# A vision retention block: half of the k copies of group 1 on GpSimd, a semaphore for each chunk of a loop turn, the early statistics chain in PSUM, and a TensorE loop without a fixed head slot

### What is the reference?

```python
def _L0_conv_ref(x, decay_h, decay_w, qkv_w, qkv_b, proj_w, proj_b, ln1_g, ln1_b, ln2_g, ln2_b, ffn_w1, ffn_b1, ffn_w2, ffn_b2, gamma):
    def retention(q, k, v, decay_h, decay_w, num_heads):      # 8 heads of 32 channels
        ...
        qk_h = jnp.einsum('bnhwc,bnHwc->bnhHw', q, k)
        qk_h = qk_h * decay_h[None, :, :, :, None]
        out_h = jnp.einsum('bnhHw,bnHwc->bnhwc', qk_h, v)
        qk_w = jnp.einsum('bnhwc,bnhWc->bnhwW', q, k)
        qk_w = qk_w * decay_w[None, :, None, :, :]
        out_w = jnp.einsum('bnhwW,bnhWc->bnhwc', qk_w, v)
        out = (out_h + out_w) * 0.5
        return out.transpose(0, 2, 3, 1, 4).reshape(B, H, W, C)
    residual = x
    h = layer_norm(x, ln1_g, ln1_b)
    qkv = h @ qkv_w + qkv_b
    q, k, v = jnp.split(qkv, 3, axis=-1)
    h = retention(q, k, v, decay_h, decay_w, HEADS)
    h = h @ proj_w + proj_b
    x = residual + h * gamma
    residual = x
    h = layer_norm(x, ln2_g, ln2_b)
    h = jax.nn.gelu(h @ ffn_w1 + ffn_b1, approximate=False) @ ffn_w2 + ffn_b2
    return residual + h
```

### What was edited?

In group 1 the copy of k of the odd chunks goes to GpSimd. The two counters of copies (one for each engine) become eight: one for each of the four chunks of a turn, for q and for k; the waits in `scores` that the loop had taken over are gone. The chain for the first layer norm of the next image, where it runs in the last stage of the one before, keeps its variance and its root in PSUM (`chain_ahead`), in the form of the second chain, which is one instruction longer than `chain_first`. `chain_first` stays in the first stage.

```diff
-    COPIES = {i: (ON_POOL, ON_ACT) for i in range(FIRST_COL, LAST_PASS)}
+    COPIES = {i: (ON_POOL, ON_POOL if i >= 2 * CHUNKS and i % 2 else ON_ACT) for i in range(FIRST_COL, LAST_PASS)}
...
-        copied = {ON_ACT: sem("act_copied"), ON_POOL: sem("pool_copied")}
+        q_copied, k_copied = [sem(f"q_copied{u}") for u in range(VBUF)], [sem(f"k_copied{u}") for u in range(VBUF)]
...
-                        pool.tensor_copy(by_line(cols[:, i % 2, j]), lines((q_img, k_img)[j], i)).then_inc(copied[ON_POOL], 1)
+                        pool.tensor_copy(by_line(cols[:, i % 2, j]), lines((q_img, k_img)[j], i)).then_inc((q_copied, k_copied)[j][i % VBUF], 1)
...
-                for engine in (ON_POOL, ON_ACT):
-                    pe.wait_ge(copied[engine], b * (LAST_PASS - FIRST_COL) + 4 * four + (j + 1 - FIRST_COL))
+                turn = b * ((LAST_PASS - FIRST_COL) // VBUF) + four + (1 - FIRST_COL // VBUF)
+                pe.wait_ge(q_copied[j], turn)
+                pe.wait_ge(k_copied[j], turn)
...
-                with nc.Fori(FIRST_COL // VBUF, LAST_PASS // VBUF, engines=bass.OrderedEngineSet([mybir.EngineType.PE]),
-                             head_slot={mybir.EngineType.PE: 0}) as four:
+                with pe.Fori(FIRST_COL // VBUF, LAST_PASS // VBUF) as four:
...
-                                       ACT.Copy).then_inc(copied[ON_ACT], 1)
+                                       ACT.Copy).then_inc((q_copied, k_copied)[j][i % VBUF], 1)
...
+            def chain_in_bank(mv, rstd, shift, tiles, step, steps_before, done):
+
+                ve, y = bank[7][:, CH:CH + tiles], bank[7][:, CH + 2 * T:CH + 2 * T + tiles]
+                nh, t = neg_half[:, 0:tiles], newton[:, 0:tiles]
+                dve.tensor_scalar(ve, mv[:, 0:tiles, 1], EPS, None, ALU.add).then_inc(step, 1)
+                dve.wait_ge(step, steps_before + 1)
+                dve.tensor_scalar(y.bitcast(I32), ve.bitcast(I32), -0.5, RSQRT_SEED,
+                                  ALU.mult, ALU.add).then_inc(step, 1)
+                dve.tensor_scalar(nh, ve, -0.5, None, ALU.mult).then_inc(step, 1)
+                n = 3
+                for _ in range(NEWTON_STEPS):
+                    for op in (lambda: dve.tensor_tensor(t, y, nh, ALU.mult),
+                               lambda: dve.tensor_tensor(t, y, t, ALU.mult),
+                               lambda: dve.scalar_tensor_tensor(out=y, in0=t, scalar=1.5, in1=y,
+                                                                op0=ALU.add, op1=ALU.mult)):
+                        dve.wait_ge(step, steps_before + n)
+                        op().then_inc(step, 1)
+                        n += 1
+                dve.wait_ge(step, steps_before + n)
+                dve.tensor_copy(rstd[:, 0:tiles], y).then_inc(root_taken, 1)
+                dve.scalar_tensor_tensor(out=shift[:, 0:tiles], in0=mv[:, 0:tiles, 0], scalar=-1.0, in1=y,
+                                         op0=ALU.mult, op1=ALU.mult).then_inc(done, 1)
...
+                chain_in_bank(mv2[:, s % 2], rstd2[:, s % 2], shift2[:, s % 2], T, chain2_step, n * CHAIN2, shift2_done)
+
+            def chain_ahead(b, p):
+
+                n, tiles = b * PAIRS1 + p, len(pair_strips(p)) * T
+                dve.wait_ge(mv1_done, tiles1(b, p))
+                chain_in_bank(mv1[:, p % 2], rstd1[:, p % 2], shift1[:, p % 2], tiles, chain1_step, n * CHAIN1, shift1_done)
...
                 if more and s in (STRIPS - 2, STRIPS + 1):
-                    chain_first(b + 1, (s - (STRIPS - 2)) // 3)
+                    chain_ahead(b + 1, (s - (STRIPS - 2)) // 3)
```

More of the change, by code:

```diff
@@ L180, in build @@
         t_bank, rot, o_one = bank[0], bank[1:3], bank[3]
-        var_eps2, root2 = bank[7][:, CH:CH + T], bank[7][:, CH + T:CH + 2 * T]
         w_in, dw_in = sem("w_in"), sem("dw_in")
@@ L346, in build @@
         raw_qk_bias, raw_up_bias = staging(P, 2 * KC), staging(P, KF)
-        def copies_to(b, i, engine):
-            return b * sum(who.count(engine) for who in COPIES.values()) \
-                + sum(who.count(engine) for e, who in COPIES.items() if e <= i)
         def columns_free(eng, b, i):
@@ L589, in scores @@
                 q, k = lines(q_img, i), lines(k_img, i)
[L590 to L593, removed]
                 for l in range(LINES):
@@ L961, in chain_second @@
             def chain_second(b, s):
                 n = strip_no(b, s)
-                mv, rstd, shift = mv2[:, s % 2], rstd2[:, s % 2], shift2[:, s % 2]
-                nh, t, y = neg_half[:, 0:T], newton[:, 0:T], root2
                 dve.wait_ge(mv2_done, (n + 1) * T)
[L967 to L984, removed]
+                chain_in_bank(mv2[:, s % 2], rstd2[:, s % 2], shift2[:, s % 2], T, chain2_step, n * CHAIN2, shift2_done)
[3 more added lines that the diff above has]
+                chain_in_bank(mv1[:, p % 2], rstd1[:, p % 2], shift1[:, p % 2], tiles, chain1_step, n * CHAIN1, shift1_done)
```

### What does the profiler show before the change?

How to read it: one execution, slowest core, us unless ns; L and a number is a source line. 1 busy time by engine, 2 the same in 40 slices (tenths; PEclk the granted TensorE clock), 3 DMA queues, 4 the chain that set the end, 5 groups by cost and what they waited for, 6 DMA issues and landing times.

```text
span 3698.0 us, 144930 instructions
## 1 busy us (share of the span) xinstructions
PE 3526.4 (95%) x61812; PEld 3341.9 (90%) x61812; DVE 2602.4 (70%) x7799; ACT 2149.7 (58%) x4170; POOL 1777.0 (48%) x1518
## 2 busy tenths in 40 slices
PE   7989999899998999989999899998999989999899
PEld 7979999799997999979998799987999879998799
DVE  5687666776668766686666866668666686666865
ACT  4565665556556566565665656656565565655655
POOL 0067820678106781067810677106770167702677
PEclk9999999899999999999999999999999999999999
DMA  3332223322233223332233322333223332233321
GB/s 106 102 102 76 78 87 101 93 76 78 87 100 101 72 78 89 99 101 71 75 96 97 96 76 73 97 97 95 76 70 100 100 93 77 67 111 96 92 75 55
DMA packets 408940, 324.62 MB, mean 88 GB/s; under 512 B 27776, under 2 KB 387456, under 8 KB 408448
## 3 DMA queue, kind: packets, MB, share of 16 engines
q1 hardware_dynamic: 408448, 317.71, 29.4%
HBM read 212.75 MB, written 104.86 MB: 86 GB/s over the span
## 4 chain that ended last, share of the span: by engine, by line
PE 84%; DVE 10%; issue 2%; ACT 2%; SPq 0%; DMA 0%; POOL 0%; ACTq 0%; DVEq 0%; POOLq 0%
PE ps L573 45%; PE ps L711 16%; DVE probs L1012 5%; PE ps L597 5%; PE ps L609 5%; PE ps L638 5%; PE ps L565 5%; PE ps L626 4%; ACT img L820 2%; DVE bn L930 1%; DVE img L1042 1%; DVE rstd L952 0%; DVE newton L951 0%; ACT cols L826 0%; DVE ps L976 0%
## 5 line engine op out<-in xcount | busy, mean ns | idle before, releaser
L1012 DVE TENSOR_TENSOR probs<-ps,decay 80x800 f32<-80x800 f32 (+2 forms) x1024 | 960.0, 977 | 144.4 <-PE ps L626 82.1
L491 POOL COPY cols<-img 128x400 f32<-128x400 f32 x256 | 229.1, 899 | 1366.6 <-PE ps L573 1180.9
L524 POOL TENSOR_TENSOR act_t<-img,act_t 128x512 fp32r<-128x512 f32 x400 | 518.6, 1296 | 426.6 <-ACT act_t L899 408.8
L895 ACT ACTIVATE img<-ps,up_bias 128x256 f32<-128x256 f32 x800 | 332.3, 466 | 640.2 <-PE ps L573 639.8
L573 PE MATMUL ps<-h_t,w_qkv 128*128 128x256 f32 x4608 | 627.1, 288 | 2.2 <-DVE shared L1021 0.2
L711 PE MATMUL ps<-w_down,act_t 128*128 128x256 f32 x4800 | 623.2, 286 | 4.3 <-POOL act_t L524 4.3
L573 PE MATMUL ps<-h_t,w_up 128*128 128x256 f32 x4800 | 621.8, 287 | 1.7 <-DVE h_t L1001 1.7
L573 PEld LDWEIGHTS ps<-h_t,w_up 128*128 128x128 f32 x4800 | 602.2, 196 | 2.9 <-DVE h_t L1001 2.8
L711 PEld LDWEIGHTS ps<-w_down,act_t 128*128 128x128 f32 x4800 | 586.2, 191 | 13.8 <-ACT img L895 4.9
L573 PEld LDWEIGHTS ps<-h_t,w_qkv 128*128 128x128 f32 x4608 | 569.5, 190 | 14.6 <-issue 5.0
L834 ACT ACTIVATE img<-ps,qk_bias 128x256 f32<-128x256 f32 x800 | 333.9, 468 | 295.4 <-PE ps L573 295.4
(11 more groups left out here) (81 smaller groups left out, 5265.6 us busy)
## 6 DMA issues: line engine op xcount, KB each, us to landing
v_own<-v_rows SPq DMA_DIRECT2D x432, 200.0 KB, 2.8
img<-in_x SPq DMA_DIRECT2D x232, 256.0 KB, 2.8
v_rows<-shared SPq DMA_DIRECT2D x400, 128.0 KB, 2.2
out<-img SPq DMA_DIRECT2D x200, 256.0 KB, 2.2
shared<-in_x SPq DMA_DIRECT2D x168, 256.0 KB, 3.0
shared<-v_rows SPq DMA_DIRECT2D x80, 200.0 KB, 2.5
img<-in_L_conv_ffn_w SPq DMA_DIRECT2D x2, 512.0 KB, 8.1
img<-in_L_conv_qkv_w SPq DMA_DIRECT2D x1, 768.0 KB, 6.1
```

The costliest lines, as they stand in the source:

```text
L491: pool.tensor_copy(by_line(cols[:, i % 2, j]), lines((q_img, k_img)[j], i)).then_inc(copied[ON_POOL], 1)
L524: pool.tensor_tensor(act_t[:, 1, ks], act_f[:, ks], act_t[:, 0, ks].bitcast(F32), ALU.subtract).then_inc(act_lo[half], 1)
L895: last = act.activation(act_f[:, k], rot[half][:, i * STRIP:(i + 1) * STRIP], ACT.Gelu, bias=up_bias[:, k:k + 1])
L1012: dve.tensor_tensor(probs[:, i % 2, heads].rearrange("p e (l n) -> p e l n", l=LINES), ps[:H, first:last + 1, 0:CH].rearrange("p e (l n) - ...
```

### What were the times without the change?

| | |
|---|---|
| time, median of 3 runs | 3702.35 us (3696.03 to 3709.52) |
| the profiled execution: its own time, its span | 3699.76 us, 3698.0 us |
| TensorE busy | 3526.4 us (95%) |
| VectorE busy | 2602.4 us (70%) |
| ScalarE busy | 2149.7 us (58%) |
| GpSimd busy | 1777.0 us (48%) |
| copies of q by GpSimd, L491 | 256, 899 ns each |
| copies of k by ScalarE, L826 | 256, 933 ns each |
| mean granted clock of TensorE | 0.983 |

### What was expected?

In the column stage VectorE's two products of a chunk, with the waits around them, were taken to set the pace; 3702 - 12 - 14 - 18 - 20 = 3638 us, predicted as 3640 us, range 3608 to 3685.

### Faster or slower?

Run time went down by 0.52%.

| | before | changed |
|---|---|---|
| median | 3699.19 us (6 runs, 3694.45 to 3709.52) | 3682.32 us (6 runs, 3676.25 to 3685.8) |
| span of the profiled execution | 3698.0 us | 3683.7 us |
| mean granted clock of it | 0.983 | 0.980 |

The ratio is 0.9948, with a 95% interval of 0.9931 to 0.9965: by this ratio 19 us faster (13 to 26), where 62 us were forecast. The two medians lie 17 us apart.

What follows compares the result with a forecast made beforehand.

Steps and rivals of the forecast that it cites:

- The copies were to save 12 us: Column stage, group 1: every second k copy on GpSimd brings four chunks to group 0's pace, 0.37 us x 4 loops x 8 images.
- The chain was to give 14 us: End of an image: next image's statistics chain in PSUM removes TensorE's waits for the low part, 14.9 us in 7 places.
- The entry of the loop was to give back 18 us: Loop entry, once an image: without padding to skip, most of TensorE's 21.7 us lost to issue ahead of L626 returns.
- the low clock behind it 20 us: After the entry stall: a smooth entry also removes the low granted clock, counted at 2.5 us an image, 20 us in all.
- The way to the other side: Column loop without fixed head: each branch back costs 1.5 us at each of 56, giving 3760 us; slower had chance 0.11.

### Why the gain was a third of the forecast

The kernel became faster by 19 us (ratio 0.9948, 0.9931 to 0.9965), and 62 us were forecast. Two of the three parts gain and one loses. Each was measured by itself on the kernel before: the early statistics chain in PSUM gives ratio 0.9929 (0.9905 to 0.9952), the plain loop 0.9971 (0.9952 to 0.9990), the moved copies of k with their semaphores 1.0023 (1.0007 to 1.0039). The main cause of the gain is thus the chain, and the main cause of its small size the copies: with them taken back, the changed kernel takes 3654.94 us where the kernel before takes 3696.15 us on the same chip, ratio 0.9886 (0.9860 to 0.9911). Of the 43 us that are missing from the forecast, the copies make some 34: the 12 us that they did not save and the 22 us that they cost.

**The copies were to save 12 us, and cost time.** This is the step that failed first. The prediction took the slower pace of group 1 (8.23 us for four chunks against 7.86) for ScalarE's load of copy and long store. But the pace is that of a ring of two: the values go into one PSUM bank, ScalarE's store empties it, and only then may the next values start. In the changed kernel with all copies of k back on ScalarE, values begin at 245.11 us, the store at 246.07 with 0.86 us, the next values at 247.17 with `0.27 <-ACT img`. The copies of k fit beside that ring. With half of them moved off ScalarE the turns stayed at 8.24 us; with the store of group 1 sent to a contiguous tile, which cuts it to 0.50 us, and all copies kept, they fell to 7.82 us. The waits of TensorE in the kernel before told it already (us in total, times, longest us):

```profile
PE ps L638 <- ACT img L820: 17.7, 64, 0.3
...
PE ps L626 <- ACT cols L826: 4.9, 25, 0.2
```

The values (L638) waited 17.7 us for the store (L820), two in each turn of group 1; the scores (L626) waited 4.9 us for the copy of k.

**Why they cost time.** In group 0 GpSimd is busy for 8.00 us of a slice of 8.00 us, with a copy of q and an addition for each chunk. The prediction said that it has no additions in group 1; but the first chunks of group 1 are copied while the last ones of group 0 are added. With the copies moved it had three in a row there behind an addition, 2.49 us, and TensorE stood up to 1.00 us for it; the first turn of group 1 rose from 8.2 us to 9.0 to 9.4 us with the copies alone, and to 8.6 to 10.4 us in the changed kernel. With the copies moved only from the fifth chunk of group 1 on, the changed kernel takes 3657.82 us, ratio 0.9888 (0.9866 to 0.9910), as without any of them: the whole loss hangs on the two copies at the crossing.

**How much they cost is explained in part.** In the changed kernel the loss is 0.6% of the time, 0.9948 against 0.9886 and 0.9888, some 22 us; group 1 accounts for 271.6 - 260.7 = 11 us of it in the profiled executions. The rest goes with the clock: its mean over the runs is 0.983 with the moved copies (six runs, 0.980 to 0.987) and 0.990 and 0.989 without them or with the late ones alone (ten runs, 0.985 to 0.995). What this difference is worth can be estimated from 17 runs of the kernel before, whose spans go from 3683.7 us at 0.987 to 3704.9 us at 0.980, 3 us for each 0.001. In one image of the eight the low clock stands inside group 1, behind waits of 0.67 and 1.00 us for GpSimd (busy time by window, changed kernel):

```profile
688.00:694.00 6.00, 4.79 (x196) 4.24 (x200) 4.18 (x5) 2.59 (x3) 5.48 (x6) 0.91 0.79 236
694.00:700.00 6.00, 6.00 (x174) 5.26 (x168) 3.77 (x4) 2.64 (x3) 2.60 (x3) 0.52 0.13 36
700.00:706.00 6.00, 5.21 (x246) 4.44 (x241) 5.57 (x6) 3.43 (x4) 4.34 (x5) 1.00 0.33 103
```

That one is part of the 11 us. Outside group 1 the two profiled executions differ most in group 0, 300.5 against 287.4 us, where both kernels run the same instructions; the time at the lower clock there is 96 against 55 us. No run shows that the copies bring this about. And on the kernel before the moved copies left the mean clock as it was (0.9815 beside 0.9816) and cost 8.5 us (3 to 14) by the ratio, 8.4 us by the sum of group 1. Why the clock is lower with them in the changed kernel stays open.

**The chain was to give 14 us, and gave about 26 (18 to 35).** The mechanism held: the seven waits of TensorE for the low part of h, 14.9 us, are gone. Its size was off, because the term counted the idle time alone. Behind five of the seven waits the granted clock was low (0.72 over the next 6 us in one of them, 24 matmuls in 4.32 in place of 3.04 us), and that goes too: from loop to loop the sum over the images fell by 24.6 us. VectorE makes the low part of h (what is left of h when its float32r part is taken off; TensorE waits for it) behind the chain, and the chain was long: 5.5 us in SBUF in the kernel before (468.73 to 474.19), 2.5 us in PSUM in the changed one (474.31 to 476.77). In SBUF it was stretched by GpSimd; timeline of VectorE and GpSimd, kernel before:

```profile
468.85 2.69 POOL L524 TENSOR_TENSOR act_t<-img,act_t 128x512 fp32r<-128x512 f32 x2 [1.22 <-ACT act_t L899]
471.51 1.29 POOL L483 TENSOR_TENSOR img<-img,down_bias 128x512 f32<-128x512 f32 x1
```

```profile
468.93 1.25 DVE L946 TENSOR_SCALAR rstd<-var_eps 128x4 int32<-128x4 int32 x1
470.22 0.16 DVE L950 TENSOR_TENSOR newton<-rstd 128x4 f32<-128x4 f32 x1
470.42 1.15 DVE L951 TENSOR_TENSOR newton<-newton,neg_half 128x4 f32<-128x4 f32 x1
471.60 1.22 DVE L952 SCALAR_TENSOR_TENSOR rstd<-newton,rstd 128x4 f32<-128x4 f32 x1
```

Three steps take 1.15 to 1.25 in place of 0.16 us, and each of them ends as an instruction of GpSimd ends (470.2, 471.5, 472.8). The same three are stretched ahead of each of the seven waits; with the chain in PSUM no step is. The Trainium skill, SBUF — State Buffer, Who interferes with whom, says that GpSimd shares its port pair with VectorE, that a VectorE instruction with two SBUF inputs contends with a GpSimd instruction that reads SBUF, and that the later one is blocked until the other ends. The trace agrees for the two stretched steps with two SBUF inputs, 1.15 and 1.22 us where 0.16 us is needed, and for the step ahead of them, which began at 470.22 between two instructions of GpSimd and took 0.16 us. The first stretched step, 1.25 us, reads one tile only, so its length does not follow from the rule for two inputs.

**The entry of the loop was to give back 18 us, and the low clock behind it 20 us; both together gave 11 (4 to 18).** This is the second step that failed. TensorE does reach the first scores of the loop 18 us sooner (73.4 to 55.4 us over the eight images). But the first turn has other waits that the stall had hidden, and the prediction put them at nothing: values of the first turn stand 1.3 to 2.2 us for v to land in four images of the changed kernel, and in the others it is issue, 0.9 to 1.8 us. Over four kernels with the fixed slot and four with the plain loop, TensorE is idle for 12.6 and 28.6 us in group 0: of the 18 us, 16 come back there. The low clock behind the entry was mis-sized. The prediction had a row for what a slice at low clock costs, 2.9 us for 8 us, but none for the 2.5 us an image that it counted. With the fixed slot the clock falls in group 0 in all 32 images of the four traces, with the plain loop still in 19 of 32, and the time at low clock shrinks from 93 to 71 us, worth some 8 us and not 20 by that row. In the changed kernel's own trace it did not shrink at all (93 and 96 us; 0.50 for two slices of 8 us in the first image), and group 0 takes 300.5 us in place of 285.1.

**The way to the other side** was a loop that pays for each branch back. It does not: with the plain loop alone put into the kernel before, turns of group 0 behind the first take 7.81 to 7.88 us at full clock, with the fixed slot 7.82 to 7.89 us, and the gaps ahead of the first scores of a turn sum to 10.3 us in the changed kernel and 10.5 us before. No run shows a cost of 1.5 us at a branch back.

### What carries over to other kernels?

Before an engine is relieved, ask what its instruction waits for and what waits for it: an engine with 1.8 us of work in a chunk of 2.06 us looks full, but the pace was that of two steps taking turns on one PSUM bank; four chunks stayed at 8.24 us with less load on that engine, and fell to 7.82 us when one step of the ring was cut from 0.86 to 0.50 us. Work moved to an engine that is free in a stage arrives while it is still busy with the stage before; count the first chunks apart from the rest. And take a stall out together with what stands behind it: a load that it hid can be the next wait (16 of 18 us came back at the entry of the loop), while a stall that pulled the clock down can be worth more than its length (24.6 us for 14.9 us of waits).

### What did the runs show of the hardware?

A single idle stretch of 2.13 us on TensorE was followed in five of seven places of the kernel before by a time at the lower of the two clocks, 1.2 in place of 2.4 GHz, and in 19 of 28 places over the four kernels that have this wait. The Trainium skill, TensorE: Matmul & The Clock Gate, Part 1: The HAM clock gate, says that the clock is gated by how busy the array has been, and gives these two levels; the trace agrees in these 19 places, where idleness comes first. The difference between executions of one and the same kernel goes with this clock: 21 us between spans at 0.987 and at 0.980.

A VectorE step on 128x4 numbers took 1.15 to 1.25 us beside a GpSimd instruction of 1.3 us, and 0.16 us in the form with the variance and its root in PSUM, where none of the steps was stretched.

ScalarE's store of 128x400 numbers out of PSUM took 0.86 us into the image, where the numbers of a column lie 80 apart, and 0.50 us into a contiguous tile.

Entering the loop with its head at a fixed slot cost 2.2 to 3.0 us each time in the kernel before, and 1.6 to 3.2 us over the 32 entries of four kernels, while the branches back cost nothing that shows (turns of 7.81 to 7.88 us at full clock with the plain loop, 7.82 to 7.89 us with the fixed slot). The Trainium skill, Runtime: NRT & Kernel Launch, Instruction fetch mechanics, says that a taken branch whose target is not in the fetched window has to wait for a fetch; the stall went with the padding and its branch (stretch up to the loop 73.4 to 53.8 us), which agrees, but no run here shows the fetch itself.
